# Two 256-column products of one hidden state merged into one 512-column product in three of four sequences

## The diff under test

The weights of both products lie side by side in one tensor, `layer_split`. In sequences 0, 1 and 2 one call, `neighbours_and_own`, makes for each token tile one group of 6 matmuls with 512 moving columns: bank `first` gets tile 0, bank `second` tile 1, each with the neighbours' product in its first half and the own product in the second. One semaphore step tells that both are done. The readers take half of each of the two banks. `aggregate` writes one of these banks, and so waits for `add_own` too. Calls and banks around them are moved. Sequence 3 stays as it was.

```diff
-        split = {w: sb(f"split_{w}", [P, 2, FC, D], F32R) for w in "qkvoij"}
+        split = {w: sb(f"split_{w}", [P, 2, FC, D], F32R) for w in "qkvo"}
+        layer_split = sb("layer_split", [P, 2, FC, 2 * D], F32R)
+        split["j"], split["i"] = layer_split[:, :, :, :D], layer_split[:, :, :, D:]
...
+        def half_of_each(pair, half):
+            first, second = pair
+            return banks[:, first:second + 1:second - first, D * half:D * half + D]
...
             # ScalarE
-            neighbours_hi(0, bank=1)
+            neighbours_hi(0, pair=(1, 2))
...
             copy_probs(3, 1, bank=4)
+            neighbours_hi(1, pair=(6, 7))
             copy_probs(3, 2, bank=2)
             copy_probs(3, 3, bank=0)
-            neighbours_hi(1, bank=7)
...
-            neighbours_hi(2, bank=6)
+            neighbours_hi(2, pair=(6, 7))
...
             # VectorE
-            neighbours_lo(0, bank=1)
-            add_own(0, bank=2)
+            neighbours_lo(0, pair=(1, 2))
+            add_own(0, pair=(1, 2))
...
-            add_own(1, bank=7)
-            add_input(2, bank=6)
+            add_input(2, bank=1)
...
             norm_2(2)
-            neighbours_lo(1, bank=7)
+            neighbours_lo(1, pair=(6, 7))
+            add_own(1, pair=(6, 7))
             normalise(3, 0, bank=5)
...
-            neighbours_lo(2, bank=6)
+            neighbours_lo(2, pair=(6, 7))
             norm_2(3, 0)
-            add_own(2, bank=7)
+            add_own(2, pair=(6, 7))
             norm_2(3, 1)
             add_aggregate(2, bank=6)
...
             # TensorE
+            def neighbours_and_own(n, banks_of_tiles, freed=()):
+                if n == 0:
+                    pe.wait_ge(w_lo["j"], 1)
+                    pe.wait_ge(w_lo["i"], 1)
+                pe.wait_ge(gt_ok, left(n))
+                await_readers(freed)
+                for bank, tile in zip(banks_of_tiles, range(TT)):
+                    products = [(k, u, v) for k in range(FC) for u, v in PASSES]
+                    for m, (k, u, v) in enumerate(products):
+                        done = pe.matmul(banks[:, bank], GT[n][:, u, k, tokens(tile)], layer_split[:, v, k],
+                                         start=(m == 0), stop=(m == len(products) - 1))
+                done.then_inc(mj_mm, 1)
...
-            neighbours(0, bank=1, freed=((r_ok, 2),))
+            neighbours_and_own(0, (1, 2), freed=((r_ok, 2), (of_ok, 2),))
             turn_probs(2, 1, bank=3, freed=((min_ok, 21),))
-            own(0, bank=2, freed=((of_ok, 2),))
             scores(3, 0, (0, 5, 6, 7), freed=((pt_ok, 9), (v_ok, 4), (min_ok, 24),))
-            aggregate(0, bank=1)
+            aggregate(0, bank=1, freed=((mib_ok, 1),))
...
-            own(1, bank=7)
-            project_out(2, bank=6)
-            neighbours(1, bank=7, freed=((mib_ok, 2),))
+            neighbours_and_own(1, (6, 7))
+            project_out(2, bank=1, freed=((min_ok, 31),))
             turn_probs(3, 2, bank=2, freed=((pt_ok, 13),))
-            turn_probs(3, 3, bank=0)
+            turn_probs(3, 3, bank=0, freed=((x1_ok, 3),))
...
-            aggregate(1, bank=7)
+            aggregate(1, bank=7, freed=((mib_ok, 2),))
...
-            neighbours(2, bank=6)
-            own(2, bank=7, freed=((out_ok, 2),))
-            aggregate(2, bank=6)
+            neighbours_and_own(2, (6, 7), freed=((out_ok, 2),))
+            aggregate(2, bank=6, freed=((mib_ok, 3),))
```

More of the change, by code:

```diff
@@ L343, in hidden_hi, with neighbours_hi @@
                 before(act, mj_mm, n)
-                before(act, mi_mm, n)
                 act.activation(GT[n][:, HI, :, tokens(t)], in_chunks(bank, t), ACT.Relu).then_inc(gthi_ok, 1)
-            def neighbours_hi(n, t=None, bank=0):
+            def neighbours_hi(n, t=None, bank=0, pair=None):
                 act.wait_ge(mj_mm, left(n, last(t)))
                 before(act, a_mm, n)
-                act.activation(MJ[n][:, HI, span(t)], by_tile(bank, t), ACT.Copy).then_inc(mjhi_ok, 1)
+                product = by_tile(bank, t) if pair is None else half_of_each(pair, 0)
+                act.activation(MJ[n][:, HI, span(t)], product, ACT.Copy).then_inc(mjhi_ok, 1)
             weight_hi('k')
@@ L577, in hidden_lo, with neighbours_lo, add_own @@
                 relu_lo(GT[n], bank, t, gt_ok)
-            def neighbours_lo(n, t=None, bank=0):
+            def neighbours_lo(n, t=None, bank=0, pair=None):
                 dve.wait_ge(mjhi_ok, left(n, last(t)))
-                dve.tensor_tensor(MJ[n][:, LO, span(t)], by_tile(bank, t), MJ[n][:, HI, span(t)].bitcast(F32),
+                product = by_tile(bank, t) if pair is None else half_of_each(pair, 0)
+                dve.tensor_tensor(MJ[n][:, LO, span(t)], product, MJ[n][:, HI, span(t)].bitcast(F32),
                                   ALU.subtract).then_inc(mj_ok, 1)
-            def add_own(n, t=None, bank=0):
+            def add_own(n, t=None, bank=0, pair=None):
                 if n == 0:
                     dve.wait_ge(deg_ok, 1)
-                dve.wait_ge(mi_mm, left(n, last(t)))
+                if pair is None:
+                    dve.wait_ge(mi_mm, last(t) + 1)
+                else:
+                    dve.wait_ge(mj_mm, left(n))
                 dve.wait_ge(x1b_ok, n + 1)
+                product = by_tile(bank, t) if pair is None else half_of_each(pair, 1)
                 for i, k in enumerate(tiles(t)):
-                    done = dve.scalar_tensor_tensor(out=OUT[n][:, k], in0=by_tile(bank, t)[:, i], scalar=deg[:, k:k + 1],
+                    done = dve.scalar_tensor_tensor(out=OUT[n][:, k], in0=product[:, i], scalar=deg[:, k:k + 1],
                                                     in1=X[n][:, k], op0=ALU.mult, op1=ALU.add)
```

## The program it belongs to

```python
h = relu(layernorm(x))
q, k, v = h @ Wq.T + bq, h @ Wk.T + bk, h @ Wv.T + bv      # 8 heads of 32
attn = softmax(where(adj == 0, -inf, q @ k.T / sqrt(32)))
x = x + (attn @ v) @ Wo.T + bo
h = relu(layernorm(x))
mi = h @ Wi.T                                              # own
mj = h @ Wj.T                                              # neighbours
x = x + deg * (mi + b) + adj @ mj                          # deg: row sums of adj
```

## Where the time went without the edit

| | us |
|---|---|
| median of 2 runs | 98.9 (98.36 to 99.44) |
| the profiled execution, its own time | 98.8 |
| its span on the slowest core (core 0) | 96.7 |
| spans of the eight cores | 94.9 to 96.7 |
| TensorE matmul busy | 83.2 (86%) |
| ScalarE busy | 68.4 (71%) |
| VectorE busy | 62.9 (65%) |
| GpSimd busy | 34.7 (36%) |

### Profiler output for the unedited kernel

The page is one execution under the profiler, slowest core; times in us unless marked ns, Lnnn a source line. Parts: engine busy times, 40 slices in busy tenths (PEclk is TensorE's granted clock), DMA queues, the critical chain, the costliest instruction groups (busy, mean ns, idle before and its releaser), DMA issues.

```text
span 96.7 us, 2563 instructions; the slowest of 8 cores (94.9 to 96.7 us)
## 1 busy us (share of the span) xinstructions
PE 83.2 (86%) x918; PEld 70.3 (73%) x918; DVE 62.9 (65%) x231; ACT 68.4 (71%) x191; POOL 34.7 (36%) x45
## 2 busy tenths in 40 slices
PE   5972399199896999997999999996999999999880
PEld 5961399098786975886897679794578975998880
DVE  0430951879388209773589992699498767969571
ACT  5022161829999999789999999999959997421310
POOL 1245714999989400023503001305305180075000
PEclk9999957999999999999999999999999999999999
DMA  2579898400000000000000000000300000030303
GB/s 55 139 239 229 171 199 287 173 2 0 10 3 0 0 7 0 0 7 0 0 0 7 0 0 0 10 0 0 109 10 0 0 0 0 7 109 3 109 0 109
DMA packets 4828, 4.81 MB, mean 50 GB/s; under 512 B 464, under 2 KB 4688, under 8 KB 4816
## 3 DMA queue, kind: packets, MB, share of 16 engines
q1 hardware_dynamic: 4816, 4.66, 18.1%
HBM read 3.61 MB, written 1.05 MB: 48 GB/s over the span
## 4 chain that ended last, share of the span: by engine, by line
PE 50%; DVE 16%; SPq 11%; DMA 8%; issue 7%; ACT 4%; DVEq 0%; ACTq 0%
PE banks L741 19%; SPq L168 11%; DMA X<-in_x 8%; PE banks L788 7%; PE banks L733 7%; PE banks L814 6%; DVE PR L524 5%; PE banks L803 5%; PE banks L749 4%; PE banks L859 2%; ACT PR L320 2%; ACT MJ L350 1%; DVE XN L480 1%; DVE GT L498 1%; DVE raw_i L590 1%
## 5 line engine op out<-in xcount | busy, mean ns | idle before, releaser
L320 ACT ACTIVATE PR<-PR,MN 128x256 f32<-128x256 f32 x64 | 31.8, 508 | 1.7 <-DVE MN L524 1.7
L524 DVE CUSTOM_DVE_ANT_0 PR<-banks,mask 128x256 f32<-128x256 f32 x64 | 23.2, 416 | 6.1 <-PE banks L788 6.1
L329 ACT ACTIVATE PT<-banks 128x1024 f32<-128x1024 f32 x16 | 16.0, 1018 | 0.1
L733 PE MATMUL banks<-HT,split_k 128*128 128x256 f32 x48 | 7.5, 305 | 6.3 <-DVE HT L498 6.3
L320 ACT ACTIVATION_READ_ACCUMULATOR PR<-PR,MN 128x1 f32 x64 | 12.8, 200 | 0.0
L733 PEld LDWEIGHTS banks<-HT,split_k 128*128 128x128 f32 x48 | 6.6, 206 | 7.1 <-issue 3.5
L244 POOL TENSOR_TENSOR OT<-OF,OT 128x512 fp32r<-128x512 f32 x3 | 3.9, 1288 | 21.1 <-ACT OT L339 21.1
L469 DVE BATCH_NORM_STATS2 bn<-X 128x6 f32<-128x256 f32 x16 | 6.1, 417 | 8.1 <-DMA X<-in_x 8.0
L803 PEld LDWEIGHTS banks<-idn,PR 64*128 64x128 f32 x256 | 9.0, 139 | 2.8 <-issue 1.8
L803 PE MATMUL banks<-idn,PR 64*128 64x64 f32 x256 | 10.7, 227 | 0.4 <-ACT PR L320 0.4
L250 POOL TENSOR_TENSOR X<-X,deg_bias 128x512 f32<-128x512 f32 x4 | 5.1, 1282 | 15.5 <-DVE X L560 15.5
(11 more groups left out here) (65 smaller groups left out, 144.4 us busy)
## 6 DMA issues: line engine op xcount, KB each, us to landing
X<-in_x SPq DMA_DIRECT2D x3, 256.0 KB, 7.5
rows<-in_bias_rows SPq DMA_DIRECT2D x1, 384.0 KB, 10.7
X<-in_x SPq DMA_DIRECT2D x2, 128.0 KB, 2.2
raw_k<-in_weights SPq DMA_DIRECT2D x1, 256.0 KB, 4.5
raw_q<-in_weights SPq DMA_DIRECT2D x1, 256.0 KB, 6.4
adj_i<-in_adjacency SPq DMA_DIRECT2D x1, 256.0 KB, 7.1
raw_v<-in_weights SPq DMA_DIRECT2D x1, 256.0 KB, 7.7
raw_o<-in_weights SPq DMA_DIRECT2D x1, 256.0 KB, 11.1
```

The costliest lines, as they stand in the source:

```text
L320: done = act.activation(PR[n][:, h, t], PR[n][:, h, t], ACT.Exp, scale=-1.0, bias=MN[n][:, h, t:t + 1], accum_out=DEN[n][:, h, t:t + 1])
L329: act.activation(PT[:, u], banks[:, bank:bank + 2], ACT.Copy).then_inc(pt_ok, 1)
L524: done = dve.tensor_tensor_reduce(out=PR[n][:, h, t], in0=by_tile(bank, None)[:, t], in1=mask[:, t], scale=-SCALE, scalar=3e38, op0=ALU.ad ...
L733: done = pe.matmul(dst[:, N * i:N * i + N], w[:, u, k, P * k_out:P * k_out + P], src[:, v, k], start=(m == 0), stop=(m == len(products) - 1))
```

## Timing with the edit

Slower: a run takes 6.3% more time than it did.

| | before | changed |
|---|---|---|
| median | 99.4 us (10 runs, 98.36 to 102.84) | 105.6 us (11 runs, 104.8 to 106.56) |
| ratio, 95% interval | | 1.0632 [1.0579, 1.0685] |
| profiled execution, its own time | 98.8 us | 106.4 us |
| spans of the eight cores | 94.9 to 96.7 us | 99.9 to 104.3 us |

The account below looks back on a forecast made before the run. It took hand-overs between TensorE, ScalarE and VectorE, each working its list in order, to set the end. Shifts of 1.2 + 1.3 + 2.1 = 4.6 us, less 1 us of slack, gave 98.9 + 3.6 = 102.5 us, range 100.5 to 104.3.

Parts of the forecast that it names:

- Slower, by waits and not by streaming: Whole kernel: added waits on both products outweigh the small streaming gain; slower by over 2% had chance 0.82.
- The width wins 0.5 us: Merged products: twelve 512-column matmuls take 2.6 us for 2.8, so 0.2 us per sequence, 0.5 in all.
- Shifts of 1.2, 1.3 and 2.1 us by the merges in sequences 0, 1 and 2: Sequences 0, 1, 2: later readers and aggregates delay what follows by 1.2, 1.3 and 2.1 us, streaming gains included.
- 1 us taken off: Sequences 0 and 1: part of their shifts vanishes in slack the engines have between stages, 1 us off the sum.
- the low end of the range, 100.5 us: Strongest not-slower case: slack swallows both early shifts, leaving the tail's 2.1 us less 0.5 us of streaming.
- The mis-sized term: Merged call's length: in sequence 0 it runs from 58.0 to 60.7; twelve wide matmuls estimated at 2.6 us.
- 4.6 - 1 = 3.6 us: Whole kernel: shifts of 1.2 + 1.3 + 2.1 us, less 1 us for slack, added to 98.9 us.
- the starting point: 98.9 us: Time of the kernel before, to which the forecast added 3.6 us to reach 102.5 us.

## Looking back

### Why the prediction was right in its direction and wrong in its size

The main cause of the 6.3% is serialisation. Two products that were made apart, each just ahead of its reader, became one step: nobody may read the first until the second is done, the next calls of TensorE stand behind both, and the aggregate waits for the reader of the own product because it writes one of the shared banks. With the two products of sequence 0 alone made apart again its delay is gone, and so with those of sequence 1. From the hidden state of sequence 0 to the last addition this adds 5.73 us (37.99 to 43.72) on cores with full clock. The runs divide it:

- Joint completion: 1.99 us. With the two products in the changed places, but each in its own bank with its own semaphore, sequence 0 took 0.61 us less and sequence 2 took 1.38 us less, and the kernel 102.9 us instead of 105.6. In sequence 0 this is the 0.57 us for which TensorE stood ahead of the aggregate until the own addition was done; whether a free bank for that aggregate would have won it too was not run.
- The wait of the aggregate on the own addition: 1.30 us, 1.17 of it in sequence 2 and 0.13 in sequence 1. With the aggregates of these two sequences in free banks the kernel took 103.5 us.
- Both products ahead of the calls that follow: 1.42 us in sequence 1, the rest there. The output projection of sequence 2 has its first matmul 3.64 us after the start of the hidden state's low part instead of 2.25, 1.39 later, and VectorE is idle for it for 3.20 us instead of 0.52.
- The late start: 1.02 us in sequence 0, the rest there. The merged call needs its second bank from the beginning and starts 2.03 us after the start of the low part instead of 0.78; of these 1.25 us some 0.2 come back before the aggregate, as both products now follow each other without the calls that stood between them.

The last two are remainders, read from the traces and not undone by themselves. No run undid the first two together; their shares of sequence 2 add up to its whole delay (1.38 + 1.17 = 2.55 us). What each sequence costs in all is measured: with sequence 0 put back the chain lost 1.61 us, with sequence 1 put back 1.56 us.

Point by point:

- **Slower, by waits and not by streaming**: right. With 256-column matmuls in the merged places the kernel took 105.4 us, the same.
- **The width wins 0.5 us**: wrong, it wins 0.06 us at most (43.78 against 43.72 us of chain). The prediction put twelve wide matmuls at 2.6 us for the 2.8 of twenty-four narrow ones, as they halve the weight loads. But twelve wide ones start 233 ns apart, 2.8 us in all, and narrow ones 116 ns apart; both products are complete 3.04 us after the first start in either form, and the next product starts 2.90 or 2.91 us after it. The weight loads already ran beside the matmuls and cost nothing that the width could save. "TensorE: Matmul & The Clock Gate" of the Trainium skill (Back-to-back issue gap) gives 131 ns per matmul of 512 columns in a sustained stream of weight loads and matmuls, and about 216 ns for an isolated one. This trace disagrees with the first: 233 ns with a fresh weight load for each, near the second.
- **Shifts of 1.2, 1.3 and 2.1 us by the merges in sequences 0, 1 and 2**: the places and the mechanism were right, each was too small. They measured 1.63, 1.55 and 2.55 us. The mis-sized term is the length of the merged call. The prediction had the merged product ready 2.7 us after its start in sequences 0 and 2; the copy started 3.08 and 3.10 us after it, as the twelve matmuls take 2.8 us and not 2.6 at their pitch, and the last one lasts 0.40 us, longer than one pitch. In sequence 1 the projection came 1.39 us later and not 1.2; the other 0.13 us is the aggregate's bank.
- **1 us taken off, as the engines' slack would take up part of the first two shifts**: this step failed, and with it the low end of the range, 100.5 us, which let both shifts vanish (and took 0.5 us of streaming off a tail that already held it). None of the delay was given back. Putting sequence 0 back won 1.61 us of its 1.63, putting sequence 1 back 1.56 of its 1.55. The three stages are links of one chain, although each engine has idle time somewhere.
- **The clock**: missing from the prediction. TensorE's idle time ahead of the last merged aggregate grew from nearly nothing (0.02 us on core 0) to 2.61 us, and five of eight cores then had 1.2 GHz granted instead of 2.4; on one of them the eight matmuls of the aggregate took 1.78 us instead of 1.19, and the chain of the five took 44.80 us instead of 43.72. As the slowest core is the metric, this 1.1 us should count nearly in full; that is argued and not measured by itself. It fits that with the aggregates in free banks the chain was 1.31 us shorter and the kernel 2.1 us. With idle times of 1.21 and 1.41 us, or with the gap filled by matmuls on zeros, the clock held on all eight cores. In the four kernels that kept the 2.61 us it fell on 5, 5, 4 and 7 of eight. So the idle time is the reason; the filling made no chain shorter than 44.49 us, as the filler outlasted the gap.

In sum the forecast was 4.6 - 1 = 3.6 us. Shifts too small by 1.1 us and slack of 1.0 us that was not there make it the 5.7 us by which the chain grew; 1.1 us of clock make it 6.8. The medians of the time differ by 6.2 us; why it is not the full 6.8 stays open. Another 0.5 us of the miss is the starting point: 98.9 us was the median of two runs, and ten give 99.4.

Two ways to read earlier were not run. With 512 columns the first bank holds the first token tile of both products and is finished after six of the twelve matmuls, about 1.4 us before the second (an estimate from 233 ns each). With a semaphore step of its own ScalarE could copy that tile while TensorE writes the other bank, at the price of readers' calls cut in two. So the layout ties the two products of a tile together, but the wait for both tiles was a choice. With 256 columns the neighbours' halves of both banks could be made first and told early; ScalarE would then read one half of a bank while TensorE writes the other. By "PSUM — Partial Sum Buffer" of the Trainium skill (PSUM bank collisions raise a hardware error) such accesses of two engines collide even in different columns of a bank; no run here shows it.

### What to carry to other kernels

Merging two products into a wider one is bought with the earlier product's readiness. Before doing it, look at who reads each product, at what stands behind it in TensorE's order, and at who writes its bank next; here at most 0.06 us of gain stood against 5.7 us of waiting. Take the pitch of a product from its matmuls and not from its weight loads, which run a matmul ahead. When adding up such delays, count to the end of the last matmul and not to its issue, and take slack off only for a link of which the trace shows that it had been waiting for something else.

### What was not expected of the hardware

- Twelve matmuls of 512 columns are complete as late as twenty-four of 256: 3.04 us in both forms, at 233 and 116 ns from one to the next. Half as many weight loads won nothing, as they ran beside the matmuls.
- An idle time of 2.61 us of TensorE was followed by the lower clock on 21 of 32 cores, in four kernels that have it, and with 1.21 or 1.41 us, or with the gap filled, on none of 24. In the changed kernel all eight cores have the same idle time and five of them fell, so the same program has two lengths, 1.1 us apart.
- Plain fp32 matmuls on zeros show as two each: sixteen calls gave 32 rows and 3.73 us.
